# Extracting the first two experts' rows one at a time instead of as a pair

## What was changed

The experts are taken in the groups (0), (1), (2, 3), (4, 5), (6, 7), where they were taken in four pairs. The scratch tiles are laid out by group, the counters count groups, and a list names the accumulation bank that a group's differences go into, since there are five groups and four banks (the fifth group reuses the second's). Two calls `extract(0)` and `extract(1)` now stand around `choose(0)`.

```diff
 SLOT_TILES = CAP // P
 PAIRS = E // 2
 LATER = ROWS // HB * PADDED - L
+TAKEN = ((0, 1), (1, 2), (2, 4), (4, 6), (6, 8))
+STEP_BANKS = (1, 4, 2, 3, 4)
 PREPARED_AHEAD = 3
 FOUND_FIRST = 56
 FOUND_BETWEEN = 2
@@ -278,8 +280,8 @@
         exps = work[2][:, 0:SEG]
 
         marked_off, numbered = (
-            room.bitcast(F16)[:, 0:2 * TB * L].rearrange("p (g k c l) -> p g k c l", g=PAIRS, k=2, l=L)
-            for room in (work[0], work[2]))
+            [room.bitcast(F16)[:, 4 * first * L:4 * end * L].rearrange("p (k c l) -> p k c l", k=2, l=L)
+             for first, end in TAKEN] for room in (work[0], work[2]))
         keep = take("xin", 4 * L).bitcast(F16).rearrange("p (a b) -> p a b", b=L)
         rank = take("xn", TB * (L + 2) // 2).bitcast(F16).rearrange("p (a b) -> p a b", b=L + 2)
         half_const = take("setup", half_table.shape[1] // 2).bitcast(F16)
@@ -288,8 +290,8 @@
             "p (s a b) -> p s a b", s=2, a=2)
         steps = take("xin", TB * (L + 2) // 2).bitcast(F16).rearrange("p (a b) -> p a b", b=L + 2)
         sc = sb("sc", [P, 16])
-        wanted = sb("wanted", [P, PAIRS, 2])
-        shared = sb("shared", [P, PAIRS, 4])
+        wanted = sb("wanted", [P, E])
+        shared = sb("shared", [P, TB])
         trial = sb("trial", [P, 2, 4])
         passed = sb("passed", [P, 3])
         spread = sb("spread", [P, 2, E])
@@ -721,10 +723,11 @@
             act.wait_ge(b1_turned, 1)
             act.activation(b1_cols[:, :], banks[:, 2, 0:E * FC], ACT.Copy).then_inc(b1_ready, 1)
 
-            for pair in range(PAIRS):
-                act.wait_ge(shifted_ready, pair + 1)
-                act.activation(steps[:, 4 * pair:4 * pair + 4, :].rearrange("p a b -> p (a b)"),
-                               banks[:, 1 + pair, 0:4 * (L + 2)], ACT.Copy).then_inc(steps_ready, 1)
+            for g, (first, end) in enumerate(TAKEN):
+                act.wait_ge(shifted_ready, g + 1)
+                act.activation(steps[:, 2 * first:2 * end, :].rearrange("p a b -> p (a b)"),
+                               banks[:, STEP_BANKS[g], 0:2 * (end - first) * (L + 2)], ACT.Copy
+                               ).then_inc(steps_ready, 1)
 
             def normalise_rows(e):
 
@@ -924,24 +927,31 @@
             pe.wait_ge(spread_in_ready, 1)
             pe.matmul(banks[:, 5, 0:E], cut["ones"], spread_in[:, 0, :], start=True, stop=True).then_inc(spread_done, 1)
 
-            def offsets(pair):
-
-                pe.wait_ge(totals_ready, pair + 1)
-                into = banks[:, 0, 16 * pair:16 * pair + 10]
-                last = numbered[:, pair, :, :, L - 1:L].rearrange("p k (e h) a -> p h k (e a)", h=2)
-                pe.matmul(into[:, 0:8], half["before"],
-                          numbered[:, pair, :, :, L - 1:L].rearrange("p k c a -> p (k c a)"), start=True, stop=False)
-                pe.matmul(into[:, 1:8:2], half["ones"], last[:, 0], start=False, stop=True)
-                pe.matmul(into[:, 8:10], half["ones"], last[:, 0, 0], start=True, stop=False)
-                pe.matmul(into[:, 8:10], half["ones"], last[:, 1, 0], start=False, stop=True).then_inc(offsets_ready, 1)
-
-            def differences(pair):
-
-                pe.wait_ge(rank_ready, pair + 1)
-                if pair == 0:
+            def offsets(g):
+
+                pe.wait_ge(totals_ready, g + 1)
+                first, end = TAKEN[g]
+                n = end - first
+                into = banks[:, 0, 16 * g:16 * g + 5 * n]
+                ends_of = numbered[g][:, :, :, L - 1:L]
+                last = ends_of.rearrange("p k (e h) a -> p h k (e a)", h=2)
+                pe.matmul(into[:, 0:4 * n], half["before"],
+                          ends_of.rearrange("p k c a -> p k (c a)"), start=True, stop=False)
+                pe.matmul(into[:, 1:4 * n:2], half["ones"], last[:, 0], start=False, stop=True)
+                pe.matmul(into[:, 4 * n:5 * n], half["ones"], last[:, 0, 0], start=True, stop=False)
+                pe.matmul(into[:, 4 * n:5 * n], half["ones"], last[:, 1, 0], start=False, stop=True
+                          ).then_inc(offsets_ready, 1)
+
+            def differences(g):
+
+                pe.wait_ge(rank_ready, g + 1)
+                if g == 0:
                     pe.wait_ge(base_ready, 2)
-                ranked = rank[:, 4 * pair:4 * pair + 4, :]
-                into = banks[:, 1 + pair, 0:4 * (L + 2)]
+                first, end = TAKEN[g]
+                if STEP_BANKS[g] in STEP_BANKS[:g]:
+                    pe.wait_ge(steps_ready, STEP_BANKS.index(STEP_BANKS[g]) + 1)
+                ranked = rank[:, 2 * first:2 * end, :]
+                into = banks[:, STEP_BANKS[g], 0:2 * (end - first) * (L + 2)]
                 pe.matmul(into, half["steps"], ranked.rearrange("p a b -> p (a b)"), start=True, stop=False)
                 pe.matmul(into.rearrange("p (e h t) -> p h e t", h=2, t=L + 2)[:, 1], half["wrap"],
                           ranked.rearrange("p (e h) t -> p h e t", h=2)[:, 0], start=False, stop=True
@@ -951,7 +961,7 @@
 
                 if q == 0:
                     pe.wait_ge(onehot_ready, e + 1)
-                    pe.wait_ge(steps_ready, e // 2 + 1)
+                    pe.wait_ge(steps_ready, next(g for g, (first, end) in enumerate(TAKEN) if e < end) + 1)
                 if e:
                     pe.wait_ge(row_used, 2 * e + q - 1)
                 for m in range(4):
@@ -998,15 +1008,15 @@
                                        w2_ring[:, e % 2, f, :], start=f == 0, stop=f == FC - 1)
                 mm.then_inc(down_ready, 1)
 
-            for pair in range(PAIRS):
-                offsets(pair)
-                if pair == 0:
+            for g, (first, end) in enumerate(TAKEN):
+                offsets(g)
+                if g == 0:
                     pe.wait_ge(spread_in_ready, 2)
                     pe.matmul(banks[:, 5, 2 * E:4 * E], cut["ones"],
                               spread_in[:, 1:3, :].rearrange("p a b -> p (a b)"),
                               start=True, stop=True).then_inc(spread_done, 1)
-                differences(pair)
-                for e in (2 * pair, 2 * pair + 1):
+                differences(g)
+                for e in range(first, end):
                     if e < E - 1:
                         for q in range(2):
                             ranks(e, q)
@@ -1321,19 +1331,22 @@
                                             bounds[:, 1, 2 * e + part:2 * e + part + 1], None, ALU.is_ge)
                 ins.then_inc(onehot_ready, 1)
 
-            def extract(pair):
-
-                cols = slice(4 * pair, 4 * pair + 4)
+            def extract(g):
+
+                first, end = TAKEN[g]
+                n = end - first
+                cols = slice(2 * first, 2 * end)
                 both = lambda a: a.rearrange("p (e h) l -> p e (h l)", h=2)
+                cutoff = banks[:, 5, first:end].unsqueeze(2).broadcast_to([P, n, 2 * L])
+                for kind, compare in enumerate((ALU.is_lt, ALU.is_equal)):
+                    dve.tensor_tensor(both(marked_off[g][:, kind]), both(gone[:, cols]), cutoff, compare
+                                      ).then_inc(dve_own, own.one())
+                dve.wait_ge(dve_own, own.all())
                 flat = lambda a: a.rearrange("p k c l -> p (k c l)")
-                cutoff = banks[:, 5, 2 * pair:2 * pair + 2].unsqueeze(2).broadcast_to([P, 2, 2 * L])
-                for kind, compare in enumerate((ALU.is_lt, ALU.is_equal)):
-                    dve.tensor_tensor(both(marked_off[:, pair, kind]), both(gone[:, cols]), cutoff, compare
-                                      ).then_inc(dve_own, own.one())
-                dve.wait_ge(dve_own, own.all())
-                dve.tensor_tensor_scan(flat(numbered[:, pair]), keep[:, :, :].rearrange("p a b -> p (a b)"),
-                                       flat(marked_off[:, pair]), 0.0, ALU.mult, ALU.add).then_inc(totals_ready, 1)
-                if pair == 0:
+                dve.tensor_tensor_scan(flat(numbered[g]), keep[:, 0:4 * n, :].rearrange("p a b -> p (a b)"),
+                                       flat(marked_off[g]), 0.0, ALU.mult, ALU.add
+                                       ).then_inc(totals_ready, 1)
+                if g == 0:
                     dve.wait_ge(sum_spread, 1)
                     dve.reciprocal(sc[:, 5:6], banks[:, 3, 0:1]).then_inc(dve_own, own.one())
                     dve.tensor_scalar(spread_in[:, 1, :], cut["first_of_expert"], sc[:, 1:2], None, ALU.mult
@@ -1341,32 +1354,31 @@
                     dve.wait_ge(dve_own, own.all())
                     dve.tensor_scalar(spread_in[:, 2, :], cut["first_of_expert"], sc[:, 5:6], None, ALU.mult
                                       ).then_inc(spread_in_ready, 1)
-                dve.wait_ge(offsets_ready, pair + 1)
+                dve.wait_ge(offsets_ready, g + 1)
                 by_expert = lambda a: a.rearrange("p (e h) -> p e h", h=2)
```

(51 more changed lines are left out.)

## What the kernel has to compute

```python
# x: 32 x 120000, padded to 938 frames of 128 samples in each row
h = frames @ dct.T                                  # 32 x 938 x 128
h = h + causal_convolution(layernorm(h))            # per channel, along the frames
x_flat = layernorm(h).reshape(32 * 938, 128)
probs = softmax(x_flat @ Wr, axis=0)                # 8 experts, over all rows
vals, idx = top_k(probs.T, 1024)                    # 1024 rows for each expert
hid = gelu(x_flat[idx] @ W1 + b1)                   # 8 x 1024 x 512
out_e = hid @ W2 + b2                               # 8 x 1024 x 128
out = h + zeros.at[idx].add(vals * out_e)
```

## Where the time went without the edit

| what | value |
|---|---|
| time, median of 3 runs (lowest to highest) | 650.21 us (647.81 to 653.93) |
| profiled execution, its own time | 655.05 us |
| span of the profiled execution | 653.3 us |
| VectorE busy | 447.4 us (68%) |
| TensorE matmuls busy, mean granted clock | 399.2 us (61%), 0.815 |
| GpSimd busy | 299.0 us (46%) |
| GpSimd gathers (L1548) | 64, 66.3 us, mean 1036 ns |
| GpSimd scatters (L1560) | 64, 102.2 us, mean 1597 ns |
| VectorE scan (L1334), in the stretch from 430 us | 3, 6.5 us, mean 2179 ns |

### One profiled run, no edit

One profiled execution on the slowest core, in us unless ns is written; L12 is line 12 of the kernel. 1 busy time (PEld: TensorE's weight loads), 2 busy tenths in 40 slices (PEclk: granted clock), 3 DMA queues, 4 the chain that ended last, 5 costly groups with the idle time before them and its releaser, 6 DMA issues.

```text
span 653.3 us, 11670 instructions
## 1 busy us (share of the span) xinstructions
PE 399.2 (61%) x3465; PEld 321.5 (49%) x3465; DVE 447.4 (68%) x1690; ACT 292.9 (45%) x562; POOL 299.0 (46%) x207
## 2 busy tenths in 40 slices
PE   1877848879787766887840000133269999989400
PEld 1767748765487666874520000022236777757400
DVE  3767777587747786759988888888996877543100
ACT  2577860025577873004655544300047776845000
POOL 0356640015636663004630000057777778887774
PEclk9988887898988997999975555555559999998855
DMA  7469803489655740459979960011112345443332
GB/s 151 92 151 260 179 7 81 114 178 287 166 117 113 125 73 11 116 127 284 251 255 346 336 204 0 0 34 47 47 52 80 40 64 100 71 69 34 28 31 21
DMA packets 87289, 77.40 MB, mean 118 GB/s; under 512 B 15562, under 2 KB 84106, under 8 KB 86986
## 3 DMA queue, kind: packets, MB, share of 16 engines
q1 hardware_dynamic: 74986, 53.04, 33.9%
q0 software_dynamic: 11264, 8.40, 9.3%
q10 hardware_dynamic: 992, 15.37, 7.1%
HBM read 52.27 MB, written 39.39 MB: 140 GB/s over the span
## 4 chain that ended last, share of the span: by engine, by line
issue 33%; DVE 24%; PE 19%; POOL 12%; ACT 5%; DMA 3%; DVEq 1%; ACTq 1%; SPq 0%; POOLq 0%
PE banks L997 6%; POOL out L1560 5%; PE banks L984 5%; POOL small L1538 5%; PE banks L786 4%; DVE stats L1098 3%; DVE xn L1122 2%; POOL small L1516 2%; DVE xn L1276 2%; PE banks L775 1%; ACT xn L614 1%; DMA wr_c<-in_L_ffn_Wr 1%; DVE xn L1334 1%; ACT hid L605 1%; DVE place L1386 1%
## 5 line engine op out<-in xcount | busy, mean ns | idle before, releaser
L1098 DVE BATCH_NORM_STATS2 stats<-hid 120x6 f32 (+1 forms) x512 | 105.9, 278 | 32.9 <-ACT hid L605 31.5
L1548 POOL DMA_INDIRECT hid<-kept,index x64 | 66.3, 1036 | 114.7 <-DVE index L1390 95.8
L1560 POOL DMA_INDIRECT out<-hid,index x64 | 102.2, 1597 | 28.6 <-issue 17.9
L1538 POOL TENSOR_TENSOR small<-small,powers 120x16 f32<-120x16 f32 x16 | 46.4, 2901 | 108.6 <-DVE small L1116 108.6
L786 PE MATMUL banks<-const,xt 128*120 128x128 f32 x512 | 76.3, 298 | 27.4 <-ACT xt L600 27.4
L685 ACT ACTIVATE xt<-banks 128x480 f32<-128x480 f32 x64 | 36.4, 571 | 114.9 <-PE banks L871 114.9
L786 PEld LDWEIGHTS banks<-const,xt 128*120 128x120 f32 x512 | 67.3, 201 | 34.1 <-ACT xt L600 22.5
L851 PE MATMUL banks<-xn,ring 122*120 122x128 f32 x512 | 67.8, 296 | 21.9 <-DMA xn<-s 12.3
L851 PEld LDWEIGHTS banks<-xn,ring 122*120 122x120 f32 x512 | 65.0, 207 | 25.0 <-issue 18.1
L1516 POOL TENSOR_TENSOR small<-small,powers 120x16 f32<-120x16 f32 x16 | 47.0, 2936 | 55.2 <-DVE small L1116 55.2
L997 PE MATMUL banks<-w_ring,xn 128*128 128x128 f32 x512 | 61.2, 280 | 1.8 <-DVE hid L1446 1.8
(11 more groups left out here) (199 smaller groups left out, 689.1 us busy)
## 6 DMA issues: line engine op xcount, KB each, us to landing
kept<-out ACTq DMA_DIRECT2D x1, 15008.0 KB, 51.6
xin<-in_x SPq DMA_DIRECT2D x28, 480.0 KB, 6.6
out<-hid SPq DMA_DIRECT2D x14, 960.0 KB, 10.6
ring<-toeplitz SPq DMA_DIRECT2D x44, 112.5 KB
w_ring<-in_L_ffn_W SPq DMA_DIRECT2D x16, 256.0 KB, 3.2
toeplitz<-ring SPq DMA_DIRECT2D x6, 545.0 KB, 9.4
ring<-toeplitz SPq DMA_DIRECT2D x28, 84.4 KB
ring<-toeplitz SPq DMA_DIRECT2D x28, 56.2 KB
```

The costliest lines, as they stand in the source:

```text
L1098: ins = dve.bn_stats(stats[:, slot, b, :], hid[:, bass.ds(c * HB + b, 1), :].rearrange("p a k -> p (a k)"))
L1538: pool.tensor_tensor(small[:, slot, 4, :], small[:, slot, 2, :], powers[0:L, :], ALU.pow).then_inc(rstd2_ready, 1)
L1548: pool.indirect_dma_start(found[:, n, :], None, kept, bass.IndirectOffsetOnAxis(ap=index[:, n:n + 1], axis=0)).then_inc(found_in[e], 16)
L1560: pool.indirect_dma_start(rows, bass.IndirectOffsetOnAxis(ap=index[:, n:n + 1], axis=0), adds[:, n, :], None, compute_op=ALU.add, oob_is_e ...
```

## Timing with the edit

Slower: a run takes 0.59% more time than it did.

| what | before | after |
|---|---|---|
| time, median of 42 runs (lowest to highest) | 650.31 us (646.35 to 661.29) | 654.21 us (649.79 to 669.5) |
| ratio after to before, 95% interval | | 1.0059 (1.0039 to 1.0079) |
| span of the profiled execution | 653.3 us | 656.0 us |
| VectorE busy | 447.4 us | 448.7 us |
| VectorE instructions | 1690 | 1698 |

The kernel became 0.59% slower, 3.8 us by the ratio. Forecast were 653 us, with a change within 1% as the likeliest.

The account below looks back on a forecast made before the run. VectorE was taken to set the pace from the first extraction to the last choice; its chain, 1.6 + 1.6 = 3.2 us longer, put 650.2 + 3.2 at about 653 us, 8 times in 10 between 648 and 657.

Parts of the forecast that it names:

- What was to be saved: At GpSimd's first gather (428.87 us): extracting one expert instead of a pair brings the first index some 2.5 us earlier.
- What was to be added: On VectorE's chain: +1.6 us for extractions and +1.6 us for rank-product waits, making chain and feed-forward 3.2 us later.
- two extractions in place of one: On VectorE: two single-expert extractions of 3.7 us replace one pair's of 5.88 us, claimed to add 1.6 us.
- the second wait: On VectorE: the rank-product wait, 0.95 us once per pair, comes twice at about 1.3 us each, adding 1.6 us.
- Which of the two counts: At GpSimd, idle 2.73 us before the second expert's scatter: earlier gathers only lengthen idling; the feed-forward's 3.2 us delay counts.
- The way to the other side: Tensor engine's up products reach higher speed sooner, the second expert's scatter follows the earlier gathers: 2.5 us saved, about 647.5.

## Afterwards

### Why the prediction was right

**The main cause.** The kernel is 3.8 us slower (ratio 1.0059, 1.0039 to 1.0079) because VectorE's chain became longer: from its first comparison with the cutoff to the tensor engine's last rank product (the one-hot product that moves the numbers to the list's slots) it takes 66.87 us against 63.63, 3.24 us more, and the feed-forward, the weighting and the second expert's scatter all follow that product. With pairs kept and a delay of 2.74 us put into VectorE's chain, the kernel was slower by the same amount (ratio 1.0052, 1.002 to 1.0083). With the change kept and VectorE's cost paid behind the last choice instead, the time was that of before (0.9978, 0.9952 to 1.0005).

**What was to be saved: the first index some 2.5 us earlier.** Right. The first gather started 8.55 us behind the first comparison, where it had been 11.13: 2.6 us earlier.

**What was to be added: 1.6 us for two extractions in place of one, 1.6 us for the second wait.** Both held. (Two times 3.7 less the pair's 5.88 is 1.5, where the forecast wrote 1.6; 1.6 is what was measured.) A single extraction took 3.69 us against an estimate of 3.7, since only the comparisons (0.72 us for 1.22), the scan (1.16 for 2.16) and the adjustments shrink with the rows; the four small operations and the wait for the offsets don't. Two of them make 7.37 us against the 5.76 of the first pair: +1.6. The waits for the rank product rose from 2.9 to 4.5 us in total, +1.6, as the two lasted 1.24 and 1.27 us where one of 0.95 had been. The marks, in two parts of 0.87 and 0.88 us against one of 1.67, add 0.08. The Trainium skill, "VectorE: DVE Perf Modes", in the section "The TRN2 errata", states that an operation from SBUF pays a fixed extra latency per instruction whatever its size. The scan agrees that a part is fixed: halving its elements took 2.16 us to 1.16, which leaves 0.16 us that didn't shrink (2 x 1.16 - 2.16).

**Which of the two counts: the later feed-forward, not the earlier gathers.** Right. GpSimd had idled 2.73 us for VectorE's weighting ahead of the second expert's scatter; after the change it idled 4.40 us there and another 1.98 us ahead of the first. With all eight experts extracted singly, the first gather was just as early, GpSimd idled 15.78 us ahead of the first scatter, and the kernel was 2.5% slower than before.

**The way to the other side: the tensor engine reaching its higher speed sooner.** It appeared in the profiled execution, and it didn't bring the time down. The granted clock rose from the lower to the higher level near 487 us in both profiled executions, and the first eight up products took 4.75 us instead of 6.03: 1.28 us were given back in that execution. That the change causes this isn't shown: with the change kept and VectorE's cost moved behind the last choice, the up products started as early as before the change and took 5.05 us. The scatter followed the feed-forward all the same, and the gathers' lead stayed unused. Over six traces of six kernels the eight products took 4.02 to 6.03 us. The Trainium skill, "TensorE: Matmul & The Clock Gate", Part 1, states that the number of products that run at the lower clock varies from run to run; with one trace of each kernel, no run here shows it.

**What stays open.** From the first comparison to the last scatter the two traces differ by 3.10 us (228.97 against 225.87): +3.24 for VectorE, -1.28 for the clock, and +1.14 behind the second expert's scatter, where one wait for a scatter to land was 1.7 us longer than before. That the last two nearly cancel in this pair of traces is luck. The 42 runs say 2.5 to 5.1 us. How often each of the last two occurs, single executions can't tell. With all eight experts extracted singly the trace shows 13.6 us more than before and the four runs 16.4. The 2.8 us between them have a likely source, argued and not shown: the profiled execution of the kernel before was a long one. It took 655.05 us, some 4 us above the median, and its first eight up products took the longest of all six traces (6.03 us); that of the all-single kernel, at 667.73 us, lay 0.1 above its own median.

### What to carry to other kernels

Splitting a batch to start a consumer earlier pays its fixed part again on the producer, and uncovers the wait that the second half had hidden; add both up from the rows before counting the head start. Then look at where that consumer waits next: if it already idles for a later result of the same producer, as GpSimd did by 2.73 us, the head start becomes idle time and the whole delay passes through. Where the early start is wanted, let other independent work cover the wait (the second extraction ahead of the first choice brought the delay from 3.24 to 0.6 us, though here it gave up the early gather).

### What the runs showed of the hardware

Nearly every gather that GpSimd issued while VectorE's scan ran was held until the scan was over. Most gathers last 0.94 us, but the one at 437.10 us after the change lasted 2.65 and ended 0.74 us behind the end of a scan. The scan's row, and the gather's in the same timeline:

```profile
436.85 2.16 DVE L1346 TENSOR_TENSOR_SCAN xn<-xin,xn 128x960 f16<-128x960 f16 x1
437.10 2.65 POOL L1561 DMA_INDIRECT hid<-kept,index  x1 [0.30 <-issue]
```

The same holds at 427.28 us (1.83 us, 0.76 behind the scan's end) and before the change at 450.27 us (1.97 us, 0.76 behind). In the six traces all 24 gathers that started 0.09 us or more behind the start of a scan and before its end ended 0.74 to 0.76 us behind that end. Two that started only 0.03 and 0.04 us behind a scan's start lasted the usual 0.94 and 0.95 us, and there the scan took 2.22 and 2.23 us where the others of its size took 2.16: before the change, at 434.13 us,

```profile
434.10 2.22 DVE L1334 TENSOR_TENSOR_SCAN xn<-xin,xn 128x960 f16<-128x960 f16 x1
434.13 0.94 POOL L1548 DMA_INDIRECT hid<-kept,index  x1 [0.30 <-issue]
```

The Trainium skill, "GPSIMD Engine Reference", section 1 (Specifications), states that GpSimd shares its SBUF interfaces with VectorE and contends with instructions of two SBUF inputs; the scan is one, and the trace agrees that there is a hold of up to 1.7 us. It lay off the path here, since GpSimd idled for longer later.
